# A graph layer on 8192 nodes: the last of sixteen output strips finished tile by tile and stored in halves by SyncE

**Trace summary.** One profiled execution on the slowest core, in us unless ns is written; L12 is line 12 of the kernel. 1 busy time (PEld: TensorE's weight loads), 2 busy tenths in 40 slices (PEclk: granted clock), 3 DMA queues, 4 the chain that ended last, 5 costly groups with the idle time before them and its releaser, 6 DMA issues.

```text
span 964.7 us, 15721 instructions
## 1 busy us (share of the span) xinstructions
PE 880.6 (91%) x6308; PEld 818.6 (85%) x6308; DVE 535.1 (55%) x559; ACT 556.5 (58%) x982; POOL 118.1 (12%) x173
## 2 busy tenths in 40 slices
PE   0277899899899999999999999999999999999997
PEld 0166899799899999999999998989988888888885
DVE  5262251051141434165333146999988888888885
ACT  2834423325424254628866557854488787787785
POOL 4010200010000101012222103312100000000000
PEclk9999999999999999999999999999999999999999
DMA  9999999999999999999999999899999999999910
GB/s 342 418 421 420 422 418 403 414 416 405 423 416 417 415 415 419 421 420 419 419 422 417 416 420 416 348 414 363 339 423 418 397 387 390 391 385 388 388 69 33
DMA packets 53799, 373.39 MB, mean 387 GB/s; under 512 B 6096, under 2 KB 6224, under 8 KB 9312
## 3 DMA queue, kind: packets, MB, share of 16 engines
q1 hardware_dynamic: 52416, 368.14, 93.8%
q0 software_dynamic: 1312, 4.26, 1.3%
HBM read 368.18 MB, written 4.19 MB: 386 GB/s over the span
## 4 chain that ended last, share of the span: by engine, by line
PE 68%; DMA 27%; ACT 3%; SPq 1%; issue 1%; DVE 0%; POOL 0%; ACTq 0%
PE main_ps L900 33%; DMA block_sb<-adj 14%; PE main_ps L929 11%; PE main_ps L937 11%; PE main_ps L931 10%; DMA guest_sb<-rows_adj 7%; DMA block_sb<-rows_adj 4%; DMA guest_sb<-adj 2%; ACT block_sb L1008 1%; ACT guest_sb L1008 1%; PE turn_ps L946 1%; PE z_ps L878 1%; PE main_ps L910 1%; SPq L732 1%; SPq L729 1%
## 5 line engine op out<-in xcount | busy, mean ns | idle before, releaser
L900 PE MATMUL main_ps<-z_sb,block_sb 128*128 128x129 f32 (+1 forms) x3712 | 432.7, 277 | 21.0 <-DMA block_sb<-adj 20.0
L900 PEld LDWEIGHTS main_ps<-z_sb,block_sb 128*128 128x128 f32 x3712 | 424.8, 193 | 25.5 <-DMA block_sb<-adj 25.1
L1008 ACT ACTIVATE block_sb<-block_sb 128x2048 f32<-128x2048 f32 (+3 forms) x101 | 146.2, 1449 | 186.3 <-DMA block_sb<-rows_adj 186.3
L806 DVE TENSOR_TENSOR low_sb<-block_sb,high_sb 128x1024 fp32r<-128x1024 f32 x174 | 206.0, 1228 | 24.8 <-ACT high_sb L1040 24.3
L778 DVE TENSOR_TENSOR total_sb<-total_sb,main_ps 128x516 f32<-128x516 f32 (+1 forms) x98 | 67.5, 689 | 242.2 <-PE main_ps L900 242.1
L1040 ACT ACTIVATE high_sb<-block_sb 128x1024 fp32r<-128x1024 f32 x174 | 173.9, 1050 | 47.2 <-issue 37.6
L929 PE MATMUL main_ps<-high_sb,zhi_sb 128*128 128x512 f32 x456 | 180.1, 395 | 0.0
L931 PE MATMUL main_ps<-high_sb,zlo_sb 128*128 128x512 f32 x456 | 178.0, 390 | 0.0
L937 PE MATMUL main_ps<-low_sb,zhi_sb 128*128 128x512 f32 x456 | 122.5, 390 | 0.0
L900 PE MATMUL main_ps<-z_sb,guest_sb 128*128 128x129 f32 (+1 forms) x832 | 100.7, 281 | 17.4 <-issue 11.0
L900 PEld LDWEIGHTS main_ps<-z_sb,guest_sb 128*128 128x128 f32 x832 | 98.1, 197 | 18.2 <-issue 11.3
(11 more groups left out here) (55 smaller groups left out, 452.6 us busy)
## 6 DMA issues: line engine op xcount, KB each, us to landing
block_sb<-adj SPq DMA_DIRECT2D x203, 1024.0 KB, 9.1
block_sb<-rows_adj SPq DMA_DIRECT2D x74, 1024.0 KB, 10.4
guest_sb<-adj SPq DMA_DIRECT2D x53, 1024.0 KB, 7.9
guest_sb<-rows_adj SPq DMA_DIRECT2D x17, 1024.0 KB, 9.2
x_sb<-x SPq DMA_DIRECT2D x16, 256.0 KB, 9.6
out<-y_sb POOLq DMA_DIRECT2D x16, 256.0 KB, 4.4
wT_sb<-wT SPq DMA_DIRECT2D x1, 64.0 KB, 2.4
bias_sb<-b POOLq DMA_DIRECT2D x1, 64.0 KB, 7.0
```

The source lines that it names most:

```text
L806: nc.vector.tensor_tensor(low_sb[slot_of[n]][:, 2 * h:2 * h + 2], slot_ap(slot_of[n])[:, 2 * h:2 * h + 2], high_sb[(2 * k + h) % HALVES][: ...
L900: mm = nc.tensor.matmul(stat_tile(pair, c, width), tile[:, a, c * P:(c + 1) * P], z_sb[:, j, a, 0:width], start=first and a == 0 and c % 2 ...
L1008: nc.scalar.activation(piece, piece, ACT.Copy, accum_out=pieces_sb[:, s % 2, a, which:which + 1]).then_inc(pieces_done, 1)
```

**Timings so far.**

| what | value |
|---|---|
| time, median of 3 runs | 966.53 us (964.02 to 967.06) |
| the profiled execution's own time | 966.45 us |
| its span in the profile | 964.7 us |
| PE busy | 880.6 us (91%) |
| ACT busy | 556.5 us (58%) |
| DVE busy | 535.1 us (55%) |
| POOL busy | 118.1 us (12%) |
| HBM read, written | 368.18 MB, 4.19 MB |

**Task.**

```python
def reference(x, adj, L0_gnn_W, L0_gnn_b):          # x 8192x128, adj 8192x8192, fp32
    h = jnp.maximum(_layernorm(x, axis=-1), 0.0)
    A_hat = adj + jnp.eye(8192)
    d_inv_sqrt = A_hat.sum(axis=1) ** (-0.5)
    A_norm = d_inv_sqrt[:, None] * A_hat * d_inv_sqrt[None, :]
    return x + (A_norm @ h) @ L0_gnn_W.T + L0_gnn_b
```

**Change tried.** For the last output alone: ACT scales the strip's total by the row scale into `y_sb` ahead of its copy of the product; the copy is done in two halves of 256 columns, each with its own signal; PE turns the first two tiles into `turn_ps` and the last two into `z_ps`, a different bank; DVE multiplies each turned tile by the row scale and adds the scaled total, in one instruction a tile; SyncE stores the first two tiles and then the last two. The other fifteen outputs stay as they were, with GpSimd's stores.

```diff
@@ SyncE
+            e = NS - 1
+            for h in range(2):
+                sp.wait_ge(outputs_summed, e + 2 * (h + 1))
+                sp.dma_start(out_v[strip_of_output[e]][:, 2 * h * D:2 * (h + 1) * D],
+                             y_sb[:, e % 2, 2 * h:2 * h + 2].rearrange("p a d -> p (a d)")).then_inc(last_stored, 16)
+            sp.wait_ge(last_stored, 32)
@@ VectorE
+            def last_output(e):
+                dve.wait_ge(last_scaled, 1)
+                for c in range(TILES):
+                    if c % 2 == 0:
+                        dve.wait_ge(products_turned, turn_place[finals[e]] + c // 2)
+                    held = y_sb[:, e % 2, c]
+                    nc.vector.scalar_tensor_tensor(held, (turn_ps if c < TILES // 2 else z_ps)[:, c], dinv_sb[:, strip_of_output[e], c:c + 1], held,
+                                                   ALU.mult, ALU.add).then_inc(outputs_summed, 1)
...
+                elif n == NS - 1:
+                    last_output(n)
                 else:
                     sum_output(n)
@@ TensorE, turn_product
                 for c in range(TILES):
-                    mm = nc.tensor.transpose(turn_ps[:, c], hand_sb[:, c * P:(c + 1) * P],
+                    if g == finals[-1] and c == TILES // 2:
+                        mm.then_inc(products_turned, 1)
+                        pe.wait_ge(products_taken, take_place[g] + 1)
+
+                    turned = z_ps if g == finals[-1] and c >= TILES // 2 else turn_ps
+                    mm = nc.tensor.transpose(turned[:, c], hand_sb[:, c * P:(c + 1) * P],
                                              ident_sb[:])
@@ ScalarE
+            def scale_last_total(e):
+                wait_total(act, strip_of_output[e])
+                act.wait_ge(dinv_ready, NS)
+                act.wait_ge(stored[e % 2], 16 * (e // 2))
+                act.wait_ge(rows_summed, NS)
+                for c in range(TILES):
+                    ins = nc.scalar.activation(y_sb[:, e % 2, c], total_sb[:, strip_of_output[e], c, 0:D], ACT.Copy,
+                                               scale=dinv_sb[:, strip_of_output[e], c:c + 1])
+                ins.then_inc(last_scaled, 1)
+
+            def take_last(g):
+                act.wait_ge(splits_done, max(split_place[n] for n in group_order[g]))
+                wait_hand_used(act, "turn", g)
+                for h in range(2):
+                    half = slice(h * STRIP // 2, (h + 1) * STRIP // 2)
+                    nc.scalar.activation(hand_sb[:, half], main_ps[:, bank_of[g], half],
+                                         ACT.Copy).then_inc(products_taken, 1)
...
+                elif kind == "take" and n == finals[-1]:
+                    scale_last_total(NS - 1)
+                    take_last(n)
...
-                else:
+                elif n < NS - 1:
                     scale_output(n)
@@ GpSimd
-            for e in range(NS):
+            for e in range(NS - 1):
                 pool.wait_ge(outputs_scaled, e + 1)
...
             for k in range(2):
-                pool.wait_ge(stored[k], 16 * (NS // 2))
+                pool.wait_ge(stored[k], 16 * (len(range(k, NS - 1, 2))))
```

More of the change, by code:

```diff
@@ L646, in preln_gcn_kernel @@
         stored = [sem(f"stored{k}") for k in range(2)]
+        last_scaled = sem("last_scaled")
+        last_stored = sem("last_stored")
         def wait_left(engine, n):
```

**After the run.** Run time stayed within half a per cent, down by 0.29%.

The changed kernel took 963.26 us (median of 22 runs, 961.63 to 965.27) against 966.31 us for the kernel before (22 runs, 964.02 to 969.3): a ratio of 0.9971, 95% interval 0.9962 to 0.9980, so between 1.9 and 3.7 us faster, by the medians 3.05 us. The profiled execution took 964.35 us, its span is 962.6 us.

What follows compares the result with a forecast made beforehand. The launch was taken as bound by PE until its last product ends at 957.90, so only the tail counts. A shorter chain and possibly quicker issue bring the end 1.2 to 1.6 us earlier: 965.1 us, range 963.0 to 967.0.

Steps and rivals of the forecast that it cites:

- scaling the total ahead would cost nothing: ACT's four scaling instructions, 1.28 us, would fit in its 4.07 us of idle time ahead of its last copy.
- the chain would finish 1.3 us sooner: Copy, turning, addition and scaling after the last product would end near 960.0, 1.3 us ahead of 961.29.
- DVE holding the second half: In the tail, the second half is turned at about 959.1, but DVE does its first tiles until 959.4.
- The prediction's 0.32 us: Time claimed for each of ACT's four instructions of 128 columns, where one of 512 takes 0.60 us.
- 0.4 us for a copy of 256 columns: Estimate for ACT's copy of half the last product; both halves were put at 0.7 us.
- SyncE's store would land in 2.4 us: Issue to landing of the second store, from SyncE's small transfer; GpSimd's queue took 2.3 us.
- The 0.8 us from landing to the end: Stretch from the last store's landing to the span's end, kept at 0.8 us.
- the 0.30 us before the issue: Wait from finished data to GpSimd's issue of the last store; the prediction said it may shrink with SyncE.
- its own 0.1 us for the slower landing: Last store's landing: 2.4 us on SyncE's queue against 2.3 us on GpSimd's.
- 1.2 to 1.6 us was forecast: How much earlier the launch's end should come, all from the tail: 0.15% of the launch.
- a chance of 0.18: Chance given to the whole launch being faster by over 0.3%; within 0.3% had 0.77, slower 0.05.
- The strongest way to the other side: Two end stores landing one after the other, 2.4 us each from 959.4: 0.3 us later, about 966.9 us.

**Why the prediction was right on the chain and short on the store.**

The main cause of the measured gain (ratio 0.9971, interval 0.9962 to 0.9980; 3.05 us by the medians) is the tail, the stretch from the end of the last product to the end of the span, which fell from 6.80 to 4.32 us in the profiled executions, one of each kernel. Half of these 2.48 us is a shorter chain of copying, turning, adding and scaling to the finished data, and the other half is a shorter way of the store from the finished data to the end of the span, because SyncE issues it in place of GpSimd (about 1.0 us) and stores it in two halves (0.3 us). Landing is the store's completion. Kernels that share a step agree in it to about 0.01 us up to the issue:

| step | before | changed |
|---|---|---|
| last product to data complete | 3.39 us | 2.15 us |
| data complete to issue of the last store | 0.30 us | 0.03 us |
| issue to landing | 2.3 us | 1.7 us |
| landing to end of span | 0.8 us | 0.45 us |

- That scaling the total ahead would cost nothing was right: it ran in ACT's idle time, and 2.90 us of that were left before the copy.
- That the chain would finish 1.3 us sooner, with DVE holding the second half, was right: 1.24 us, and DVE began the second half 0.36 us after it was turned. The prediction's 0.32 us for one of ACT's four scaling instructions is their 1.28 us divided by four; one alone takes 0.39 us and they overlap. Its 0.4 us for a copy of 256 columns came out at 0.39 us. With the new chain alone and the store put back to GpSimd, the tail was 5.55 us and the time 964.79 us against 966.01 us (ratio 0.9989, 0.9979 to 0.9999).
- That SyncE's store would land in 2.4 us, about as GpSimd's 2.3 us, was the mis-sized term: it landed in 1.7 us. The prediction took 2.4 us from a load of 64 KB at the start of the launch, the only small transfer by SyncE on the page; it did not carry over to a store at the end, and what kept that load at 2.4 us was not tried. With only the store moved to SyncE, 256 KB landed in 2.0 us; the halving to 128 KB gave the other 0.3 us.
- The 0.8 us from landing to the end was carried over unchanged and the 0.30 us before the issue was left as a "may". They belong to GpSimd's store. The kernel before shows 0.29 to 0.31 us ahead of 14 of GpSimd's 16 issues, so this was no accident of the last one: with only the store moved, the old chain was followed by an issue after 0.02 us and an end 0.42 us after landing, and with the new chain but GpSimd's store the 0.31 and 0.78 us were back.
- Together the store's way shrank by 1.2 us, where the prediction allowed at most 0.3 us (0.2 us, if its own 0.1 us for the slower landing is counted). So 1.2 to 1.6 us was forecast, 2.48 us is what the profiles show, and 3.05 us is the timed difference. The time of 963.26 us lies inside the range of 963.0 to 967.0 us, near its low end. The ratio of 0.9971 is a change of 0.29%, and its interval reaches to both sides of the 0.3%, past which the prediction saw a chance of 0.18. That the time lies in the range is owed to the width of the range, 4 us, and not to the sum, which gave 965.1 us.
- The strongest way to the other side, two stores landing one after the other, did not occur: the first burst was all but over when the second began, and both stores landed in 1.7 us. (By its own terms, 0.3 us more than before, its time is 966.8 us and not 966.9.)

The Trainium skill, page "DMA: Bandwidth & Descriptors", section "Specifications", gives a first byte after about 1 us on GpSimd's path and about 0.6 us on SyncE's. The traces agree in direction: for the same 256 KB, the first packets moved 1.1 us after GpSimd's issue began and 0.8 us after SyncE's, in two kernels each, and the landing took 2.3 and 2.0 us.

The 0.6 us between 2.48 and 3.05 us is about half a matter of which runs are compared, and the rest is near the noise. A second series of 23 runs of the kernel before had a median of 966.01 us, which makes the difference 2.75 us. The spans in that series have a median of 964.1 us, against 961.5 us in the 22 runs of the changed kernel: 2.6 us. The time outside the span is 1.94 us on average in the one and 1.77 us in the other, and no run shows why. If the tail is the same in every run of a kernel, its median span less its tail is an estimate of where the last product ends: 957.3 us in the kernel before, 957.2 in the changed one, 957.5 with only the store moved to SyncE (963.35 - 5.82) and 957.5 with only the new chain (963.0 - 5.55). Nothing shows a gain ahead of the tail. The timed intervals, about 2 us wide, could not tell this by themselves.

**What to carry to other kernels.**

Split the tail of a launch at four points (last product, data complete, issue, landing) and price each from a row of the same kind: a store at the end from a store at the end, on the queue that will issue it. Where the trace has no such row, as here, where SyncE stored nothing in the kernel before, give the term a range of its own. The way from finished data to the end of the program can be as large a gain as the arithmetic chain before it; here each gave 1.2 us. Dividing the last copy and turn so that the engines overlap was worth 0.45 us; DVE, the slowest of them, then worked without a pause from the first turned half to the end, and a finer division was not tried. The Trainium skill, page "Perfetto Trace Analysis", section "Optimizing Scalar/DVE Operations", says that where Scalar or Vector is not saturated but causes bubbles on other engines, breaking up instructions may let work finish sooner, and this trace agrees with those 0.45 us.

**What the runs showed of the hardware that was not expected.**

The engine that issues the last store moved three things at once. From GpSimd, in two kernels: 0.30 and 0.31 us from the data to the issue, 1.1 us from there to the first packets, 2.3 us for 256 KB to land, 0.8 us from landing to the end of the span. From SyncE, with 256 KB in two kernels: 0.02 and 0.03 us, 0.8 us, 2.0 us, and 0.42 and about 0.45 us. The 0.3 us ahead of GpSimd's issue is not a constant: in the kernel before, 14 of its 16 issues came 0.29 to 0.31 us behind the data, but the two ahead of the last came 0.43 and 0.71 us behind, and what held these was not tried. What fills the time behind the landing cannot be seen in these traces and was not tried. Half the bytes on SyncE's queue landed 0.3 us sooner.
